# The experts' down products as three f16 products, their parts made on ScalarE and GpSimd

## The chip, the cores and the metric

One Trainium2 chip, all 8 cores. Each core runs the same program on its own 256 of the 2,048 tokens; there is no traffic between cores. The metric is the device time in microseconds of the slowest core. A core has the engines TensorE (PE), VectorE (DVE), ScalarE (ACT), GpSimd (POOL) and SyncE (SP, here the queue from which nearly all DMAs are issued); each works through its own list of instructions in order, and the engines meet only at semaphores.

## The reference

A transformer layer: attention with a learned bias, then a layer of eight experts. Every expert is computed for every token, and a routing weight, zero except for the best two, scales its output. Cut to the part that matters here:

```python
E, F, D = 8, 512, 128
x = x + attention(layernorm(x))
h = layernorm(x)
expert_mask = router(h)                     # [tokens, E], two of eight not zero
output = 0
for e in range(E):
    x12 = h @ W1[e] + b1[e]                 # 128 -> 1024
    x1, x2 = split(x12)
    g = x1 * gelu(x2)                       # 512 hidden values
    y = g @ W2[e] + b2[e]                   # 512 -> 128, the down product
    output += y * expert_mask[:, e]
x = x + output
```

## The kernel before

**The tokens.** A core's 256 tokens are two tiles of 128 (QT = 2). Attention goes in four units of 64 queries, each 16 steps over the keys. The router of tile 0 is computed beside attention; that of tile 1 can only be computed after the last unit, beside the experts. The work of tile 1's norms, router and weights is spread over the expert loop by a table of positions, LAST_AT, which says after which hidden step n each piece stands in its engine's list. Its two roots take twelve short dependent GpSimd instructions each (`improve_root_beside`, L174 to L180).

**The expert loop.** It has 64 hidden steps n = 0 to 63: tile t, expert e, quarter ft of the 512 hidden values (128 of them each), n = 4 (8t + e) + ft. With `to` = 8t + e there are 16 groups of four steps, called expert rounds below. Each step does:

- TensorE, `up(n)`: six f16 matmuls 128x128 by 128 columns, three for the gelu half and three for the other (W1 and the tokens are split in a high and a low f16 part, and the product of the low parts is left out). The two outputs lie in PSUM banks used in turn by three steps (PACE = 3).
- ScalarE, `gelu(n)` (L676): G from the first three.
- VectorE, `gated_hidden(n)` (L1016): `hid` = (other half + bias) times G, f32, in SBUF, two buffers by round.

and each round also does:

- TensorE, `down(to, ft)` (L1336), four per round: `hid` times W2, one f32 product of 128x128 by 128 each. An f32 product shows in the trace as two matmuls with two weight loads. The four of a round add up in the one bank SUM_BANK; the first of them waits (`pe.wait_ge(s["acc"], to)`) until VectorE has read the round before out of that bank. DOWN_AT says at which ft they stand: two after `up` with ft = 1 and two after that with ft = 2, for the round before.
- VectorE, `gather(to)` (L1029): reads the bank, scales by the routing weight, adds to the result. It stands after `gated_hidden` with ft = 2 and takes the round before.

**Before the loop.** GpSimd splits W1 expert by expert (`split_w1`, three passes over 128x1024 values: scale L511, round L513, subtract L515) into the room of used up probabilities. It ends with the roots of tile 1 and has nothing else in the loop. SyncE loads the raw W2 (L397) after the last piece of W1, in the half of `pst` whose readers are done, and then waits to store the result tiles.

The lines that say the order, in the expert loop of TensorE and VectorE:

```python
DOWN_AT = ((), (0, 1), (2, 3), ())
# TensorE
up(n)
if to > 0:
    for part in DOWN_AT[ft]: down(to - 1, part)
# VectorE
gated_hidden(n)
...                              # what LAST_AT puts here
if ft == FT - 2 and to > 0: gather(to - 1)
```

## Time and profile before

| what | value |
|---|---|
| runs | 236.69, 240.64 and 247.03 us, median 240.64 |
| profiled execution | 235.58 us; spans of the cores 231.1 to 233.8 us |
| slowest core | core 3, span 233.8 us; granted TensorE clock 0.955 to 0.978 over the cores |
| TensorE matmul | 203.1 us busy (87%), 2870 instructions |
| VectorE | 168.6 us busy (72%), 391 |
| ScalarE | 142.6 us busy (61%), 227 |
| GpSimd | 99.0 us busy (42%), 96 |

All rows are of core 3. The times are us from the start of the span. The last fifth of the span, from about 189 us, is the expert loop. In the groups of instructions, "xcount" is how many there were, then their total, the mean in ns, and the idle time of the engine just before them with what ended it. In a timeline, a row begins with start and duration, and rows of one kind that follow each other are merged.

### The profile page before, as it was taken

How to read it: one execution, taken by the hardware profiler on the slowest of the kernel's cores; microseconds unless marked ns; L12 is line 12 of the kernel's file. 1: busy time of each engine (PE TensorE's matmuls, PEld its weight loads, DVE VectorE, ACT ScalarE, POOL GpSimd, SP SyncE). 2: the span in 40 equal slices, each digit the busy share in tenths (PEclk: the TensorE clock that was granted, in tenths of full speed). 3: DMA queues.
4: the chain of work that ended last, by engine and by line, in shares of the span. 5: the costliest groups of instructions: out<-in, count | busy, mean ns of one | idle time of the engine just before them, and what ended most of it. 6: DMA issues, size and time to landing. Idle time of an engine off the chain costs nothing.

```text
span 233.8 us, 6943 instructions; the slowest of 8 cores (231.1 to 233.8 us)
## 1 busy us (share of the span) xinstructions
PE 203.1 (87%) x2870; PEld 136.6 (58%) x2870; DVE 168.6 (72%) x391; ACT 142.6 (61%) x227; POOL 99.0 (42%) x96
## 2 busy tenths in 40 slices
PE   0089947799787999799999899999899989999995
PEld 0067314424234565566656566567577769998994
DVE  0797829668987989987599885696761457778663
ACT  2026991977565768568755655558677675555562
POOL 8910157083909994700379109998400003210000
PEclk9999997679999999999999999999999999999999
DMA  5700399008830884078897781437800000000000
GB/s 117 241 0 1 71 134 87 3 11 140 151 59 3 128 145 92 3 113 130 123 222 149 127 215 47 154 94 206 228 25 3 3 3 0 3 0 17 3 0 11
DMA packets 13615, 19.04 MB, mean 81 GB/s; under 512 B 4112, under 2 KB 6416, under 8 KB 13584
## 3 DMA queue, kind: packets, MB, share of 16 engines
q1 hardware_dynamic: 13440, 18.14, 39.4%
q10 hardware_dynamic: 144, 0.47, 1.1%
q8 instruction: 22, 0.36, 0.6%
q14 instruction: 9, 0.07, 0.1%
HBM read 8.45 MB, written 0.20 MB: 37 GB/s over the span
## 4 chain that ended last, share of the span: by engine, by line
PE 55%; DVE 30%; issue 7%; ACT 4%; DVEq 0%
DVE mx L832 9%; PE psO L1255 9%; PE psS L1230 9%; PE psM L1336 6%; PE psS L1242 5%; PE psM L1170 5%; PE psS L1323 4%; DVE mx L822 4%; PE psS L1154 4%; DVE mx L830 2%; DVE shpad L844 2%; PE psX L1170 2%; DVE hid L1016 2%; PE psM L1123 1%; PE psS L1141 1%
## 5 line engine op out<-in xcount | busy, mean ns | idle before, releaser
L628 ACT ACTIVATE xn<-psS 128x1024 f32<-128x1024 f32 x64 | 65.4, 1024 | 35.8 <-PE psS L1242 35.7
L832 DVE TENSOR_REDUCE mx<-psM 128x2 f32<-128x1024 f32 x38 | 46.6, 1225 | 14.0 <-PE psM L1170 13.3
L1255 PE MATMUL psO<-xn,V 128*17 128x128 f32 x1024 | 40.4, 275 | 0.1
L1170 PE MATMUL psM<-kst,qb 64*128 64x512 f16 x108 | 25.5, 393 | 8.9 <-DVE mx L822 4.2
L468 POOL TENSOR_TENSOR pp<-prob,pp 128x2048 f16<-128x2048 f32 (+1 forms) x5 | 16.9, 3378 | 33.3 <-DVE pp L817 26.8
L1255 PEld LDWEIGHTS psO<-xn,V 128*17 128x17 f32 x1024 | 22.5, 96 | 12.7 <-issue 9.8
L1230 PE MATMUL psS<-acur,pst 128*128 128x128 f16 x384 | 29.5, 220 | 0.0
L1230 PEld LDWEIGHTS psS<-acur,pst 128*128 128x128 f16 x384 | 22.2, 98 | 8.5 <-issue 6.3
L822 DVE TENSOR_REDUCE mx<-psM 128x1 f32<-128x512 f32 x32 | 20.5, 685 | 7.9 <-PE psM L1170 7.5
L1242 PE MATMUL psS<-qb,kst 64*128 64x128 f16 x512 | 25.4, 219 | 0.0
L1336 PE MATMUL psM<-pst,hid 128*128 128x128 f32 x128 | 21.1, 289 | 0.8 <-DVE xs L1029 0.5
L676 ACT ACTIVATE G<-psS,b1s 128x128 f32<-128x128 f32 x43 | 15.5, 367 | 10.3 <-DVE hid L1016 5.6
L1323 PE MATMUL psS<-xp,prob 128*128 128x128 f16 x258 | 20.1, 219 | 0.0
L458 POOL TENSOR_TENSOR prob<-prob,ex 128x1024 f32<-128x1024 f32 x6 | 14.1, 2353 | 12.5 <-ACT ex L555 12.5
L1016 DVE SCALAR_TENSOR_TENSOR hid<-psS,b1s,G 128x128 f32<-128x128 f32 x43 | 14.6, 348 | 6.2 <-ACT G L676 5.4
L1170 PEld LDWEIGHTS psM<-kst,qb 64*128 64x128 f16 x108 | 6.2, 94 | 21.0 <-DVE mx L822 13.3
L1242 PEld LDWEIGHTS psS<-qb,kst 64*128 64x128 f16 x512 | 14.5, 94 | 6.7
L1336 PEld LDWEIGHTS psM<-pst,hid 128*128 128x128 f32 x128 | 16.7, 191 | 1.5 <-issue 1.1
L1323 PEld LDWEIGHTS psS<-xp,prob 128*128 128x128 f16 x258 | 16.7, 98 | 0.8 <-issue 0.2
L174 POOL TENSOR_TENSOR newton<-rstd 128x1 f32<-128x1 f32 x6 | 1.2, 193 | 33.4 <-DVE rstd L160 33.1
L1154 PE MATMUL psS<-xT,dJb 128*128 128x512 f32 x24 | 14.6, 720 | 0.0
L830 DVE TENSOR_REDUCE mx<-psX 128x1 f32<-128x512 f32 x20 | 13.6, 681 | 0.0
(207 smaller groups left out, 334.0 us busy)
## 6 DMA issues: line engine op xcount, KB each, us to landing
pst<-pp SPq DMA_DIRECT2D x48, 128.0 KB, 3.7
ex<-pp SPq DMA_DIRECT2D x16, 128.0 KB, 4.0
xs<-w SPq DMA_DIRECT2D x4, 512.0 KB, 4.5
xT<-w SPq DMA_DIRECT2D x4, 512.0 KB, 5.6
kst<-pst SPq DMA_DIRECT2D x12, 128.0 KB, 4.5
xs<-x SPq DMA_DIRECT2D x4, 256.0 KB, 7.5
cst<-consts SPq DMA_DIRECT2D x1, 560.0 KB, 7.3
cst<-consts ACTq DMA_DIRECT2D x1, 456.5 KB, 5.6
```

What stands on the lines that cost most here:

```text
L628: nc.scalar.activation(ET[:, k % 2, :], psS[:, k % 2, :], ACT.Exp).then_inc(s["exps"], 1)
L822: nc.vector.reduce_max(mx[:, m:m + 1], psM[:, m % 2, :], AX_X).then_inc(s["mxused"], 1)
L830: nc.vector.reduce_max(mx[:, job.m:job.m + 1], psX[:, :], AX_X).then_inc(s["mxused"], 1)
L832: nc.vector.reduce_max(mx[:, job.m:job.m + 2], psM[:, :, :], AX_X).then_inc(s["mxused"], 2)
L1016: nc.vector.scalar_tensor_tensor(hid[:, to % 2, ft, :], banks[X1_BANKS[n % PACE]][:, 0:P], b1s[:, e, ft:ft + 1], G[:, n % PACE, :], ALU.ad ...
L1154: nc.tensor.matmul(banks[row % 4], dJb[:, r, :], xT[:, cols(c)], start=True, stop=True).then_inc(s["b_ps"], 1)
L1170: nc.tensor.matmul(out, qb[side, n, gr].rearrange("p z i -> p (z i)"), kst[side, gr, cols(c)], start=True, stop=True).then_inc(s["mxs"], 1)
L1230: nc.tensor.matmul(score_bank(k, v).rearrange("p (h i) -> p h i", h=HPS)[:, :, i * IB:(i + 1) * IB], stacks[t, c][:, b, jj * P:(jj + 1) * ...
L1242: ins = nc.tensor.matmul(score_bank(k, v)[:, gr * P:(gr + 1) * P], kst[side, gr, j * P:(j + 1) * P], qb[side, n, gr].rearrange("p z i -> p ...
L1255: ins = nc.tensor.matmul(psO[32 * r:32 * r + VW, a * P:(a + 1) * P], V[:, j, at, :], ET[:, k % 2, at * P:(at + 1) * P], start=j == 0 and a ...
L1323: ins = nc.tensor.matmul(banks[bank][:, 0:P], w1p[:, e, wpart, here], xp[:, xpart, t, :], start=k == 0, stop=k == 2)
L1336: ins = nc.tensor.matmul(banks[SUM_BANK][:, 0:P], hid[:, to % 2, ft, :], w2s[:, e, ft, :], start=ft == 0, stop=ft == FT - 1)
```

## The change

The down product is computed like the up product, as three f16 products: high hidden by high W2, high by low, low by high, all into the same bank, so that each `down` now issues twelve matmuls' worth per round in place of eight f32 ones (three for each of four parts). For this:

- GpSimd splits W2 after W1, 24 instructions over 128x512 values (`split_w2`: scale into a free buffer, round, subtract; the parts land where the raw W2 was). The first `down` waits for all of it. Routing weights are divided by the scale twice.
- For each round, ScalarE rounds the 128x512 hidden values to f16 (`high_hidden`), after `gelu` of the next round's first step, and before what LAST_AT puts at that step; GpSimd subtracts to get the low part (`low_hidden`). The two roots on GpSimd now stand between these, before the low parts of rounds 2 and 5.
- `down` lags two rounds behind `up` (it was one), and stands after `up` with ft = 0 and ft = 1. It waits for GpSimd's low part. `gather` lags two rounds and stands after `gated_hidden` with ft = 3. Two rounds of `down` and `gather` follow after the last step (it was one).
- `gated_hidden` waits for the low part of two rounds earlier before it overwrites a buffer, where it waited for the down product.

```diff
-        w2s = pst[:, 1]...rearrange("p (e n d) -> p e n d", e=E, n=FT)
+        w2s = pst[:, 1]...rearrange("p (e n) -> p e n", e=E)
+        w2p = pst[:, 1]...rearrange("p (e a n d) -> p e a n d", e=E, a=2, n=FT)
+        hp = sb("hp", [P, 2, 2, FT, P], F16, ctx)
...
+                def split_w2(e):
+                    raw = w2f[e % len(w2f)]
+                    flat = w2p[:, e].rearrange("p a n d -> p a (n d)")
+                    if e == 0:
+                        pool.wait_ge(s["w2_in"], 16)
+                        pool.wait_ge(s["w_lo"], E)
+                    nc.gpsimd.tensor_scalar(raw, w2s[:, e, :], WSCALE, 1.0, ALU.mult, ALU.mult).then_inc(s["w2_sc"], 1)
+                    pool.wait_ge(s["w2_sc"], e + 1)
+                    nc.gpsimd.tensor_copy(flat[:, 0, :], raw).then_inc(s["w2_hi"], 1)
+                    pool.wait_ge(s["w2_hi"], e + 1)
+                    nc.gpsimd.tensor_tensor(flat[:, 1, :], raw, flat[:, 0, :], ALU.subtract).then_inc(s["w2_lo"], 1)
+
+                def low_hidden(to):
+                    pool.wait_ge(s["hd_hi"], to + 1)
+                    if to >= 2:
+                        pool.wait_ge(s["yps"], to - 1)
+                    nc.gpsimd.tensor_tensor(hp[:, to % 2, 1], hid[:, to % 2], hp[:, to % 2, 0],
+                                            ALU.subtract).then_inc(s["hd_lo"], 1)
...
-                for roots in ("rs1", "hrs1"):
-                    improve_root_beside(nc, pool, s[roots], g, QT - 1)
+                for e in range(E):
+                    split_w2(e)
+                for to in range(QT * E):
+                    if to == ROOT_FREE[0]:
+                        improve_root_beside(nc, pool, s["rs1"], g, QT - 1)
+                    if to == ROOT_FREE[1]:
+                        improve_root_beside(nc, pool, s["hrs1"], g, QT - 1)
+                    low_hidden(to)
...
+                def high_hidden(to):
+                    act.wait_ge(s["hd"], FT * (to + 1))
+                    if to >= 2:
+                        act.wait_ge(s["yps"], to - 1)
+                    nc.scalar.copy(hp[:, to % 2, 0], hid[:, to % 2]).then_inc(s["hd_hi"], 1)
...
                 for n in range(HIDDEN):
                     gelu(n)
+                    if n >= FT and n % FT == HIGH_AT:
+                        high_hidden(n // FT - 1)
                     if n in beside:
...
-                        dve.wait_ge(s["yps"], to - 1)
+                        dve.wait_ge(s["hd_lo"], to - 1)
...
-                    if ft == FT - 2 and to > 0:
-                        gather(to - 1)
-                gather(QT * E - 1)
+                    if ft == GATHER_AT and to > 1:
+                        gather(to - 2)
+                for to in range(QT * E - 2, QT * E):
+                    gather(to)
...
-                    pe.wait_ge(s["hd"], FT * to + ft + 1)
+                    if ft == 0:
+                        pe.wait_ge(s["hd_lo"], to + 1)
                     if to == 0 and ft == 0:
-                        pe.wait_ge(s["w2_in"], 16)
+                        pe.wait_ge(s["w2_lo"], E)
...
-                    ins = nc.tensor.matmul(banks[SUM_BANK][:, 0:P], hid[:, to % 2, ft, :], w2s[:, e, ft, :],
-                                           start=ft == 0, stop=ft == FT - 1)
+                    for k, (hpart, wpart) in enumerate(((0, 0), (0, 1), (1, 0))):
+                        ins = nc.tensor.matmul(banks[SUM_BANK][:, 0:P], hp[:, to % 2, hpart, ft, :], w2p[:, e, wpart, ft, :],
+                                               start=ft == 0 and k == 0, stop=ft == FT - 1 and k == 2)
...
-                    if to > 0:
+                    if to > 1:
                         for part in DOWN_AT[ft]:
-                            down(to - 1, part)
+                            down(to - 2, part)
...
-B2_BEFORE = (LAST_AT["add_b2"] - 2) // FT
-
-DOWN_AT = ((), (0, 1), (2, 3), ())
+GATHER_AT = 3
+B2_BEFORE = (LAST_AT["add_b2"] - GATHER_AT - 1) // FT - 1
+HIGH_AT = 0
+ROOT_FREE = (2, 5)
+
+DOWN_AT = ((0, 1), (2, 3), (), ())
```

## Rows read from the trace of the kernel before

**Rows 1.** The chain that ended last, 186 us to the end, shares by line.
```profile
by line: PE psM L1336 27.9%; PE psS L1323 20.9%; DVE hid L1016 7.3%; PE psO L1323 5.8%; issue 5.7%; PE psM L1323 5.6%; ACT G L676 3.1%; DVE xs L1029 3.0%; ACT xn L628 2.2%; PE psX L1276 1.3%; PE psO L1255 1.3%; PE psM L1304 1.0%; DVE att L8
```
**Rows 2.** One round: stretch, length; busy (count) of PE, PEld, DVE, ACT, POOL; PEclk; DMA.
```profile
221.62:223.96 2.34, 2.34 (x35) 2.32 (x32) 1.63 (x6) 1.41 (x4) 0.00 (x0) 1.00 0.03 7
```
**Rows 3.** TensorE's timeline in such a round.
```profile
221.12 0.66 PE L1336 MATMUL psM<-pst,hid 128*128 128x128 f32 x4
221.62 0.33 PE L1323 MATMUL psO<-xp,prob 128*128 128x128 f16 x3
...
222.45 0.83 PE L1323 MATMUL psS<-xp,prob 128*128 128x128 f16 x12
```
**Rows 4.** The timeline of the last hidden step and what follows it, all engines.
```profile
229.47 0.50 PE L1323 MATMUL psS<-xp,prob 128*128 128x128 f16 x6
229.48 0.35 DVE L1016 SCALAR_TENSOR_TENSOR hid<-psM,b1s,G 128x128 f32<-128x128 f32 x1 [0.49 <-ACT G L676]
229.75 0.34 DVE L1029 SCALAR_TENSOR_TENSOR xs<-psM,down_wts,xs 128x128 f32<-128x128 f32 x1
229.84 0.37 ACT L676 ACTIVATE G<-psS,b1s 128x128 f32<-128x128 f32 x1 [0.47 <-DVE hid L1016]
...
230.23 1.13 PE L1336 MATMUL psM<-pst,hid 128*128 128x128 f32 x8 [0.26 <-DVE xs L1029]
230.31 0.35 DVE L1016 SCALAR_TENSOR_TENSOR hid<-psS,b1s,G 128x128 f32<-128x128 f32 x1 [0.22 <-ACT G L676]
231.40 0.35 DVE L1029 SCALAR_TENSOR_TENSOR xs<-psM,down_wts,xs 128x128 f32<-128x128 f32 x1 [0.74 <-PE psM L1336]
```
**Rows 5.** TensorE's timeline, a down product that came late.
```profile
213.45 0.68 PE L1336 MATMUL psM<-pst,hid 128*128 128x128 f32 x4 [0.28 <-DVE xs L1029]
```
**Rows 6.** Groups of ScalarE's instructions, by shape.
```profile
L628 ACT ACTIVATE xn<-psS 128x1024 f32<-128x1024 f32 x64 | 65.4, 1024 | 35.8 <-PE psS L1242 35.7
L648 ACT CAST xp<-xT 128x128 f16<-128x128 f32 x2 | 0.6, 298 | 0.1
```
**Rows 7.** Groups of GpSimd's instructions, by shape.
```profile
L515 POOL TENSOR_TENSOR prob<-xs,prob 128x1024 f16<-128x1024 f32 x4 | 8.5, 2130 | 0.3
L475 POOL TENSOR_TENSOR qb<-qud,zm 128x512 f16<-128x512 f16 x4 | 5.1, 1286 | 11.2 <-DVE qud L769 11.2
L513 POOL CAST prob<-xs 128x1024 f16<-128x1024 f32 x4 | 4.2, 1040 | 0.3
L432 POOL TENSOR_SCALAR wqs<-cst 128x512 f32<-128x512 f32 x1 | 0.6, 617 | 0.1
```
**Rows 8.** The load of W2: SyncE's timeline, and the DMA issue with its us to landing.
```profile
157.96 0.81 SPq L397 DMA_DIRECT2D pst<-w x1
...
pst<-w SPq DMA_DIRECT2D x1, 0.5 KB, 13.4
```
**Rows 9.** Timelines at the start of the loop: VectorE, ScalarE, TensorE.
```profile
191.29 0.60 DVE L1016 SCALAR_TENSOR_TENSOR hid<-psS,b1s,G 128x128 f32<-128x128 f32 x2
...
191.38 0.26 ACT L641 COPY attT<-psX 64x128 f32<-64x128 f32 x1 [0.54 <-PE psX L1269]
...
196.32 0.33 PE L1323 MATMUL psO<-xp,prob 128*128 128x128 f16 x3
```
**Rows 10.** GpSimd's timeline: first and last of a root's twelve instructions.
```profile
195.21 0.19 POOL L174 TENSOR_TENSOR newton<-rstd 128x1 f32<-128x1 f32 x1 [28.66 <-DVE rstd L160]
...
198.22 0.19 POOL L180 TENSOR_TENSOR rstd<-rstd,newton 128x1 f32<-128x1 f32 x1
```
**Rows 11.** VectorE's timeline: first and last of the three steps of `normalize_router`.
```profile
206.07 0.32 DVE L919 TENSOR_SCALAR hr<-hr,mv,rstd 128x64 f32<-128x64 f32 x1 [0.27 <-POOL rstd L180]
...
206.68 0.23 DVE L923 TENSOR_TENSOR hr<-hr,cst 128x64 f32<-128x64 f32 x1
```
**Rows 12.** The columns of rows 2, for two stretches before the attention steps.
```profile
42.00:45.00 3.00, 2.47 (x8) 1.45 (x9) 2.53 (x5) 3.00 (x4) 0.00 (x0) 0.67 0.02 5
...
72.00:75.00 3.00, 2.29 (x37) 1.23 (x37) 1.88 (x2) 1.44 (x3) 3.00 (x2) 1.00 0.03 5
```

More of the change, by code:

```diff
@@ L258, in layer @@
         hid = sb("hid", [P, 2, FT, P], F32, ctx)
+        hp = sb("hp", [P, 2, 2, FT, P], F16, ctx)
         w1p = prob[:, :, :, :, :].rearrange("p t c r k -> p (t c r k)").bitcast(F16).rearrange(
             "p (e a n) -> p e a n", e=E, a=2)
-        w2s = pst[:, 1].rearrange("p b k -> p (b k)").bitcast(F32).rearrange("p (e n d) -> p e n d", e=E, n=FT)
+        w2s = pst[:, 1].rearrange("p b k -> p (b k)").bitcast(F32).rearrange("p (e n) -> p e n", e=E)
+        w2p = pst[:, 1].rearrange("p b k -> p (b k)").rearrange("p (e a n d) -> p e a n d", e=E, a=2, n=FT)
         w1raw = [xs[:, T - 2 * F // D:, :].rearrange("p t d -> p (t d)"), xT[:, S - 2 * F:]]
+        w2f = [raw[:, a * FT * D:(a + 1) * FT * D] for raw in w1raw for a in range(2)]
         names = ["first", "later", "bn", "rs", "xn", "tr", "xt", "kc", "kh", "kl", "units", "w_small", "w_q",
@@ L269, in layer @@
                  "exps", "av", "osb", "o_ps", "den", "att", "attb", "aT_ps", "aT", "y_ps", "bo", "y", "st",
-                 "w1_in0", "w1_in1", "w2_in", "w_sc", "w_hi", "w_lo", "b1_sc", "xn2", "xt2_ps", "xt2", "x_hi", "x_lo", "h_ps",
+                 "w1_in0", "w1_in1", "w2_in", "w_sc", "w_hi", "w_lo", "w2_sc", "w2_hi", "w2_lo", "hd_hi", "hd_lo", "b1_sc", "xn2", "xt2_ps", "xt2", "x_hi", "x_lo", "h_ps",
                  "gelu_exp", "hT_ps", "hT", "l_ps", "sig", "wd", "wT_ps", "wT", "b2_ps", "b2_in", "x2ps", "x1ps", "gl", "hd",
@@ L396, in _ @@
                 sp.wait_ge(s["scores"], 2 * T)
-                sp.dma_start(w2s, w2.rearrange("e (n p) d -> p e n d", p=P)).then_inc(s["w2_in"], 16)
+                sp.dma_start(w2s.rearrange("p e (n d) -> p e n d", n=FT), w2.rearrange("e (n p) d -> p e n d", p=P)).then_inc(s["w2_in"], 16)
                 for t in range(QT):
@@ L703, in _ @@
                     gelu(n)
+                    if n >= FT and n % FT == HIGH_AT:
+                        high_hidden(n // FT - 1)
                     if n in beside:
                         beside[n](UNITS - 1 if n == LAST_AT["copy_transposed"] else QT - 1)
+                high_hidden(QT * E - 1)
             @block.vector
@@ L997, in weigh @@
                     dve.wait_ge(s[f"w{t}"], 1)
-                    nc.vector.tensor_scalar(down_wts[:, t, :], wts[:, t, :], 1.0 / WSCALE, None, ALU.mult).then_inc(s["wd"], 1)
+                    nc.vector.tensor_scalar(down_wts[:, t, :], wts[:, t, :], 1.0 / (WSCALE * WSCALE), None, ALU.mult).then_inc(s["wd"], 1)
                 def copy_weights(t):
@@ L1431, in _ @@
                     up(n)
-                    if to > 0:
+                    if to > 1:
                         for part in DOWN_AT[ft]:
-                            down(to - 1, part)
+                            down(to - 2, part)
                     if n in beside:
                         beside[n](UNITS - 1 if n == LAST_AT["out_transpose"] else QT - 1)
-                for part in range(FT):
-                    down(QT * E - 1, part)
+                for to in range(QT * E - 2, QT * E):
+                    for part in range(FT):
+                        down(to, part)
 def x_view(x):
```

## The prediction, on record before the changed kernel was run

> **What bounds the kernel now.** I went first to the chain that ended last, then to the table of busy time by stretch, then to the timelines. From 189 us on the chain runs mostly over TensorE, and the down product has the largest share of it [rows 1]. In a late expert round, where tile 1's router no longer disturbs, TensorE is busy for all of its 2.34 us, weight loads for 2.32, VectorE for 1.63 and ScalarE for 1.41; GpSimd does nothing, and the clock is granted in full [rows 2]. So TensorE sets the pace of such a round. Its timeline gives the prices [rows 3]: four entries of the f32 down product take 221.12 to 221.62, 0.125 us each; the twelve f16 matmuls take 0.83 with the 0.22 of the last one's own length, so (0.83 - 0.22) / 11 = 0.056 us each. Check: 8 x 0.125 + 24 x 0.056 = 2.34.
>
> **The gain on TensorE.** A round's down product goes from 8 x 0.125 = 1.00 us to 12 x 0.056 = 0.67. TensorE's own work falls to 36 x 0.056 = 2.01 us per round, 0.33 less, and 16 x 0.33 = 5.3 us in all. This is worth that much only while TensorE has no wait. The f16 price comes from matmuls that each load new weights, as the new ones do. The Trainium skill, TensorE: Matmul & The Clock Gate, section Back-to-back issue gap, gives about 81 ns per matmul in a stream of weight load and matmul with 128 columns; by it the twelve would take 0.97 us and the gain would vanish. By that figure a round of before would take 2.94 us, and the trace shows 2.34 [rows 2], so the trace disagrees, and I stay with 0.056.
>
> **The wait that the new order makes.** Call P the start of `up` for the last step of a round (ft = 3). The last hidden step shows the delays behind it [rows 4]: P = 229.47; G starts at 229.84, P + 0.37; the hidden value at 230.31, P + 0.84. A gather queued behind a hidden value starts 0.27 after it (229.48 to 229.75) and takes 0.34; the down product that waited for it starts at 230.23, 0.14 after its end. The same release stands at an earlier place, where TensorE waited 0.28 for the gather [rows 5].
>
> The bank of the down sums is single, and `gather` now stands right behind the ft = 3 hidden value, while the down product that needs its bank stands right behind the next `up`. So that down product starts at P + 0.84 + 0.27 + 0.34 + 0.14 = P + 1.59. TensorE has had only two `up` to do until then, 12 x 0.056 = 0.67: it stands for 0.9 us. From there come down (0.33), `up`, down, `up` (0.33 each), and then the next P: 1.33 later. The round is 1.59 + 1.33 = **2.93 us** (2.92 before rounding), against the 2.34 of before and the 2.01 of TensorE's work. Before, between the hidden value with ft = 2 and the down product there were four `up`, counting that step's own, and half a down product: 4 x 0.33 + 0.50 = 1.83 us against the same 1.59, so the wait was covered. The gain of 0.33 per round turns into a loss of 0.59.
>
> **The new work beside it.** ScalarE's copy of 128x512: between 0.30 for 128 columns and 1.02 for 1024 [rows 6] lies 0.61. It starts when the ft = 3 hidden value is done, P + 1.2, and ends at P + 1.85; the next G is due at P + 1.59 + 0.33 + 0.37 = P + 2.29. Free, covered by TensorE's wait; without that cover ScalarE would have 1.41 + 0.61 = 2.02 of work in a round of 2.01, and cost up to a few tenths. GpSimd's subtraction of 128x512: half of 2.13 is 1.07, and the slowest two-input one of that size took 1.29 [rows 7]; I take 1.15, near the half, since it is the same operation. It ends at P + 3.1; its down product is due at P + 2.93 + 1.59 = P + 4.5. Covered by 1.4 us.
>
> **W2.** The load is issued at 157.96 and lands 13.4 us later, 171.4 [rows 8], after the last W1 piece. Per expert: scale 0.62, round about 0.6 (half of 1.04 and a fixed part), subtract 1.15, gaps 0.1 [rows 7]: 2.5 us, times 8 is 20. It ends at 191.3 (with 1.29 for the subtraction 192.5). The first down product is due at about 194.3. Covered by 3 us, which is thin.
>
> **The start of the loop.** Rounds 0 and 1 issue no down product inside them, which frees TensorE of two pairs (1.0 us) before the twelfth step. Against this, the first `high_hidden` stands ahead of `copy_transposed` on ScalarE and waits for the fourth hidden value, done at about 191.6; the copy that was made at 191.38 [rows 9] comes at 192.3, 0.9 later, and with it the output projection that TensorE waits for. Going through the steps, the twelfth starts at about 195.7, where it was 196.32 [rows 9]: -0.6.
>
> **The 13 rounds from there to the last P**, 229.47 before [rows 4, 9]: 33.15 us then, 13 x 2.93 = 38.1 now, +4.9 (this 33.15 held some side work that is now counted anew). Tile 1's norms and router sit on VectorE between hidden values, and now every delay of an ft = 3 gather moves the round. (a) The first root starts behind the low part of round 1, at about 197.2; its twelve steps last 3.2 [rows 10], to 200.4, where `normalize_tokens` was due at about 198.8: +1.6. (b) The low tokens, router statistics and variance at steps 16 to 18, about 0.8. (c) The second root, behind round 4's low part, ends about 0.5 after its taker is due, and the taker is three steps of 206.07 to 206.91, 0.84 [rows 11], of which about half found slack: +0.95. (d) `rank` directly ahead of a gather +0.55, compare +0.27, weights 0.1, transpose 0.1, `add_b2` ahead of a gather 0.3: +1.3. Together **+4.7**; between 0 (all covered) and 8, if the pieces also delay TensorE's part.
>
> **The tail.** Before, from the last P to the end of the last gather 231.75 - 229.47 = 2.28 us [rows 4]. Now: hidden value done P + 1.19, copy 0.61, subtraction 1.15, three semaphores together about 0.3, twelve matmuls 0.67 and 0.17 for the last to end, gather 0.35: P + 4.4. **+2.1**, nothing beside it.
>
> **Sum.** -0.6 + 4.9 + 4.7 + 2.1 = +11.1 us on the profiled execution's 235.58 (span 233.8 and 1.8 around it): 246.7. The lowest of the three runs is 236.69, 1.1 above the profiled one, the median 240.64 is 5.1 above. I name the time on the lowest, 246.7 + 1.1 = **248**; on the scale of the median it would be 252.
>
> **Rivals.**
>
> 1. *TensorE stays the bound* (the other side, not slower). It needs the gather's result back within 0.67 us of P. Then the 16 rounds give back 5.3, the tail takes 2.1: 232.4 on the profiled execution, 233.5 on the lowest run; the point from which it decides: a round is that delay plus 1.33, so with a delay above 1.0 the round is longer than the 2.34 of before, and below 1.0 shorter. For it: before, the same kind of order left TensorE full [rows 2]. Against it: each link of 1.59 us is a row [rows 4]. Chance 0.10, values from 229 to 238.
> 2. *GpSimd late.* If its work takes twice as long beside VectorE, W2 is ready at 171.4 + 40 = 211, and the first down product is 17 us late: 265. Each us past 194.3 counts in full. The rows of W1's split, made beside VectorE's maxima, all have the same length (8.5 us for four [rows 7]). Chance 0.04.
> 3. *The clock.* TensorE would be busy for about 2.2 of 2.93 us. The stretches of before show three quarters busy at the full grant, 2.4 GHz, in one, and in the other, eight long matmuls with a grant of 0.67, part of the stretch at 1.2 GHz, after an engine that stood [rows 12]. At 1.2 GHz a round has 24 x 0.056 = 1.34 more: 13 x 1.4 = 18, time 266. Chance 0.03.
> 4. *The wider matmul spacing.* The Trainium skill's 81 ns would make a round 1.59 + 24 x 0.081 = 3.53 instead of 2.93, eight us more: 256. Chance 0.02.
>
> **The numbers.** The gather loop has 0.81; its own range is 242 (no side work shows) to 253 (all of it, and the lift of the runs). From the bounds of W2, of the side work and of the scale of the runs, and half of rival 1's upper end, the range is 239 to 257. About 2% is what can be told from no change here, 4.7 us. Slower by more than that: 0.80 of the forecast's 0.81 and the 0.09 of rivals 2 to 4, 0.89. Rival 1's 0.10 splits in 0.04 faster and 0.06 within 2%; with the forecast's other 0.01 that is 0.07 within.
>
> **What would show it.** A late round of 2.93 us with TensorE idle for 0.8 to 0.9 of it, released by the gather (L1029's successor) at the first down product; f16 down matmuls 0.056 apart; ScalarE's copy near 0.61, GpSimd's near 1.15; W2's last part before 193; the last round's down product released by GpSimd, and 4.4 us from the last P to the end of the last gather. If late rounds take 2.0 to 2.3 us, the loop is wrong; if TensorE waits for the low part, GpSimd's price is; if the first down product waits past 195, W2's.

## The result and the profile after

The changed kernel takes 256.76 us, the median of six runs (254.91 to 263.79), against 236.81 of before in as many. The ratio is 1.084 (1.079 to 1.089), slower by 19.95 us. In some executions the cores of one die show a lower granted clock and the time is some per cent longer, as in the 263.79 here; the ratios leave those out. The profiled execution took 257.35 us where before took 235.58, 21.8 more. The forecast had 11.1 more.

The page of the kernel after, its span and the busy times:

```profile
span 255.6 us, 7156 instructions; the slowest of 8 cores (245.5 to 255.6 us)
...
PE 206.7 (81%) x2934; PEld 136.7 (53%) x2934; DVE 179.4 (70%) x391; ACT 151.9 (59%) x243; POOL 136.3 (53%) x136
```

The spans of the cores now spread over 10 us; before they spread over 2.7. The instructions of VectorE are 391 in both, and yet it is 10.8 us busier (179.4 for 168.6): instructions have become longer. That line points at a cost that the forecast did not have.

**The 21.8 us in four stretches.** They are measured between the slowest cores, core 6 after and core 3 before. P is the start of `up` for the last step of a round, as in the prediction.

| stretch | before | after | difference | forecast |
|---|---|---|---|---|
| start of the span to the first `up` | 186.85 | 194.83 | +8.0 | 0 |
| first `up` to P of round 2 | 9.47 | 8.91 | -0.6 | -0.6 |
| the 13 rounds to the last P | 33.15 | 45.14 | +12.0 | +9.6 |
| last P to the end of the last gather | 2.28 | 4.69 | +2.4 | +2.1 |

**A late round** lasts 2.93 us. The view by stretches of the kernel after, core 6 (columns as in [rows 2]), one late round and then the five-microsecond slices from 175 us on, ahead of the expert loop:

```profile
242.01:244.94 2.93, 2.17 (x40) 2.03 (x37) 1.55 (x5) 2.02 (x5) 1.16 (x1) 1.00 0.00 0
175.00:180.00 5.00, 3.96 (x88) 2.72 (x80) 4.76 (x8) 1.72 (x2) 4.70 (x7) 1.00 0.02 3
180.00:185.00 5.00, 1.67 (x21) 1.05 (x22) 3.87 (x6) 2.23 (x4) 4.70 (x7) 0.57 0.00 0
185.00:190.00 5.00, 5.00 (x65) 3.33 (x62) 2.15 (x5) 1.87 (x3) 4.70 (x7) 0.50 0.00 0
```

In the late round TensorE is busy for 2.17 of 2.93 us at the full clock, where it had no gap before [rows 2]. The timeline of that round shows what it waits for:

```profile
242.69 0.83 PE L1361 MATMUL psS<-xp,prob 128*128 128x128 f16 x12
...
244.13 0.34 DVE L1066 SCALAR_TENSOR_TENSOR xs<-psM,down_wts,xs 128x128 f32<-128x128 f32 x1
244.25 0.62 ACT L729 CAST hp<-hid 128x512 f16<-128x512 f32 x1 [0.15 <-DVE hid L1053]
...
244.62 0.49 PE L1376 MATMUL psM<-pst,hp 128*128 128x128 f16 x6 [0.76 <-DVE xs L1066]
...
244.94 1.16 POOL L537 TENSOR_TENSOR hp<-hid,hp 128x512 f16<-128x512 f32 x1 [1.77 <-ACT hp L729]
```

The twelve matmuls of the first row are the gelu halves of the last two steps; the seventh, six times 0.056 later at 243.03, is P. The gather starts at 244.13, P + 1.10. TensorE stands for 0.76 us and starts the down product at 244.62, 0.49 after the gather's start (0.34 and 0.15), at P + 1.59. The copy on ScalarE ends at P + 1.84 and GpSimd's subtraction at P + 3.07. Some of the waits of the kernel after: us in total, how often, and the longest:

```profile
PE psM L1376 <- DVE xs L1066: 11.0, 14, 2.1
...
PEld psM L1376 <- POOL hp L537: 1.5, 2, 0.9
```

TensorE waits 14 times for a gather, 11.0 us in all. Its weight loads wait twice for GpSimd by the profile, once in the tail; the other one, at 205.31, comes 0.4 us after GpSimd's end (203.77 + 1.15) and 0.12 after the end of a gather (204.85 + 0.34), so there the gather was the last. GpSimd's result is late in the tail alone.

**The start.** VectorE's timeline there, core 6 after, tile 0's router:

```profile
171.00 0.22 DVE L939 TENSOR_TENSOR hr<-psM,cst 128x64 f32<-128x64 f32 x1 [2.26 <-PE psM L1325]
...
174.50 1.02 DVE L137 SCALAR_TENSOR_TENSOR rstd<-newton,rstd 128x1 f32<-128x1 f32 x1
...
176.81 1.25 DVE L956 TENSOR_SCALAR hr<-hr,mv,rstd 128x64 f32<-128x64 f32 x1
...
179.38 1.20 DVE L966 TENSOR_TENSOR hu<-hr 128x64 f32<-128x64 f32 x1
...
183.67 0.67 DVE L980 TENSOR_TENSOR hg<-hr,hu 128x64 f32<-128x64 f32 x1
```

And GpSimd's, of which the subtractions (L531) matter, with the first and the last row of W2's split:

```profile
170.46 0.62 POOL L527 TENSOR_SCALAR xs<-pst 128x512 f32<-128x512 f32 x1 [4.04 <-DMA pst<-w]
...
174.34 1.16 POOL L531 TENSOR_TENSOR pst<-xs,pst 128x512 f16<-128x512 f32 x1
...
176.85 1.16 POOL L531 TENSOR_TENSOR pst<-xT,pst 128x512 f16<-128x512 f32 x1
...
179.35 1.15 POOL L531 TENSOR_TENSOR pst<-xT,pst 128x512 f16<-128x512 f32 x1
...
189.40 1.16 POOL L531 TENSOR_TENSOR pst<-xT,pst 128x512 f16<-128x512 f32 x1
```

Three of VectorE's instructions stand beside a subtraction, and each ends with it or up to 0.08 us later: 175.52 beside 175.50, 178.06 beside 178.01 (the two started within 0.04 of each other), 180.58 beside 180.50. One of them works on one column. The step at L956 took 0.31 before and the one at L966 0.23. GpSimd's rows beside them are not longer than its others. So the two engines aren't both slowed: here the one holds the other. From the router's first row to its last (L939 to L980) 13.3 us pass; before, the same stretch was 170.75 to 178.11, 7.4. Over the eight cores it is 9.0 to 13.3 us after and 7.4 to 8.4 before, and the loop starts 17.1 to 23.8 us after the router's first row where it started 16.1 to 17.2 after it; the core with the shortest router (4) has the 17.1 and the one with the longest (6) the 23.8.

ScalarE and TensorE then stop behind the router, in the order of their lists. From ScalarE's and TensorE's timelines, core 6 after:

```profile
181.87 0.26 ACT L682 ACTIVATE hu<-hu 128x64 f32<-128x64 f32 x1 [4.73 <-DVE hu L970]
...
177.45 0.63 PE L1293 MATMUL psO<-xn,V 128*17 128x128 f32 x16
...
183.09 1.06 PE L1293 MATMUL psO<-xn,V 128*17 128x128 f32 x16 [4.13 <-ACT xn L656]
```

A small step of the router stands in ScalarE's list ahead of the attention's activations (L656), so ScalarE stood for 4.73 us and TensorE behind it for 4.13. After this stop the same sixteen matmuls take 1.06 us where they took 0.63, and the slice from 185 to 190 has a granted clock of 0.50, 1.2 GHz, with TensorE busy throughout. Before, all three slices have 1.00 and TensorE busy for 5.00, 5.00 and 4.85. The 0.57 of the slice ahead of it is a mean; while TensorE worked in that slice, from 183.09 on, it was 0.50 too. Busy time times clock gives 3.96 + 1.67 x 0.50 + 5.00 x 0.50 = 7.3 us of full-speed work in those 15 us, against 14.85: 7.6 less, nearly the whole 8.0 by which the loop starts later. 4.2 of it is standing time (14.85 - 10.63 busy) and 3.3 the clock.

**The tail**, core 6 after:

```profile
250.80 1.16 POOL L537 TENSOR_TENSOR hp<-hid,hp 128x512 f16<-128x512 f32 x1 [1.77 <-ACT hp L729]
...
252.01 1.17 PE L1376 MATMUL psM<-pst,hp 128*128 128x128 f16 x12 [0.71 <-POOL hp L537]
...
253.22 0.35 DVE L1066 SCALAR_TENSOR_TENSOR xs<-psM,down_wts,xs 128x128 f32<-128x128 f32 x1 [1.52 <-PE psM L1376]
```

The last product starts when GpSimd is done. Its twelve matmuls take 1.17 us here, with a granted clock of 0.64 over 252.0 to 253.3, after TensorE had stood for 0.71; on core 0 they take 0.84, and the tail is 4.36 us there.

### The profile page after: what moved, and what is told of

Same layout as the page of the kernel before. It is cut to its first block, busy times and chain, and to the rows that moved or that the text cites. A ratio compares the mean times of both kernels' runs of the same rounds, so it can differ in the third digit from the quotient of the medians.

```text
span 255.6 us, 7156 instructions; the slowest of 8 cores (245.5 to 255.6 us)
## 1 busy us (share of the span) xinstructions
PE 206.7 (81%) x2934; PEld 136.7 (53%) x2934; DVE 179.4 (70%) x391; ACT 151.9 (59%) x243; POOL 136.3 (53%) x136
## 4 chain that ended last, share of the span: by engine, by line
PE 50%; DVE 29%; issue 8%; ACT 5%; POOL 3%; POOLq 0%; DVEq 0%; ACTq 0%
PE psO L1293 8%; PE psS L1268 8%; DVE mx L869 7%; PE psM L1208 5%; PE psS L1280 5%; PE psS L1361 4%; PE psM L1376 4%; DVE mx L859 4%; PE psS L1192 4%; DVE mx L867 2%; DVE rstd L137 2%; PE psX L1208 2%; PE psM L1161 1%; DVE newton L133 1%; PE psS L1179 1%
## 5 line engine op out<-in xcount | busy, mean ns | idle before, releaser
L656 ACT ACTIVATE xn<-psS 128x1024 f32<-128x1024 f32 x64 | 65.2, 1023 | 38.0 <-PE psS L1280 37.8
L1293 PE MATMUL psO<-xn,V 128*17 128x128 f32 x1024 | 41.7, 282 | 4.3 <-ACT xn L656 4.1
L537 POOL TENSOR_TENSOR hp<-hid,hp 128x512 f16<-128x512 f32 x16 | 18.5, 1156 | 36.7 <-ACT hp L729 36.7
L1268 PE MATMUL psS<-acur,pst 128*128 128x128 f16 x384 | 30.8, 226 | 0.0
L1268 PEld LDWEIGHTS psS<-acur,pst 128*128 128x128 f16 x384 | 23.2, 101 | 8.8 <-issue 6.5
L1376 PE MATMUL psM<-pst,hp 128*128 128x128 f16 x192 | 16.7, 228 | 11.7 <-DVE xs L1066 11.0
L1053 DVE SCALAR_TENSOR_TENSOR hid<-psS,b1s,G 128x128 f32<-128x128 f32 x43 | 14.7, 348 | 13.1 <-ACT G L704 10.7
L1361 PE MATMUL psS<-xp,prob 128*128 128x128 f16 x258 | 21.6, 228 | 0.2
L1376 PEld LDWEIGHTS psM<-pst,hp 128*128 128x128 f16 x192 | 12.4, 102 | 14.0 <-issue 12.4
L1361 PEld LDWEIGHTS psS<-xp,prob 128*128 128x128 f16 x258 | 17.3, 103 | 0.9 <-issue 0.5
```

What stands on the lines that cost most here:

```text
L537: nc.gpsimd.tensor_tensor(hp[:, to % 2, 1], hid[:, to % 2], hp[:, to % 2, 0], ALU.subtract).then_inc(s["hd_lo"], 1)
L656: nc.scalar.activation(ET[:, k % 2, :], psS[:, k % 2, :], ACT.Exp).then_inc(s["exps"], 1)
L1268: nc.tensor.matmul(score_bank(k, v).rearrange("p (h i) -> p h i", h=HPS)[:, :, i * IB:(i + 1) * IB], stacks[t, c][:, b, jj * P:(jj + 1) * ...
L1293: ins = nc.tensor.matmul(psO[32 * r:32 * r + VW, a * P:(a + 1) * P], V[:, j, at, :], ET[:, k % 2, at * P:(at + 1) * P], start=j == 0 and a ...
L1361: ins = nc.tensor.matmul(banks[bank][:, 0:P], w1p[:, e, wpart, here], xp[:, xpart, t, :], start=k == 0, stop=k == 2)
L1376: ins = nc.tensor.matmul(banks[SUM_BANK][:, 0:P], hp[:, to % 2, hpart, ft, :], w2p[:, e, wpart, ft, :], start=ft == 0 and k == 0, stop=ft ...
```

## The experiments

Two theories stood at first. **Holding:** a GpSimd instruction that reads SBUF keeps a VectorE instruction waiting that reads both inputs from SBUF, and some with one; W2's split does this to the router, `low_hidden` to tile 1's norms. **Lateness:** the parts of W2, or the whole of the new order, come late as such, or the start was late through the load, the clock or the larger program. Beside them the round's own law, delay of the gather plus what stands between it and the next P, was tested. Each experiment's ratio is to the kernel before on the same chip, with its 95% interval; a point below is one per cent of the kernel before, and the changed kernel stands 8.4 points above it.

**Where the down product stands.** In the changed kernel the four parts are moved to later steps:

```diff
-DOWN_AT = ((0, 1), (2, 3), (), ())
+DOWN_AT = ((), (0, 1), (2, 3), ())      # e1_down12
+DOWN_AT = ((), (), (0, 1), (2, 3))      # e2_down23
```

> The changed kernel with the down products moved back to behind the steps with ft = 1 and 2 (two each); gather stays behind ft = 3. Theory A (a round is as long as the way from the ft = 3 step through G, hidden value and gather to the down product that needs the bank, 1.59 us, plus what TensorE still has to do from there to the next such step): behind the down product's start come two pairs of down products and one up, 1.00 us, so late rounds last 1.59 + 1.00 = 2.59 us instead of 2.93, and the time falls by 13 x 0.34 = 4.4 us against the changed kernel. Rival B (the rounds are as long as ScalarE's and GpSimd's new work makes them): rounds stay at 2.93 us and the time stays.

> The changed kernel with the down products moved to behind the steps with ft = 2 and 3 (two each). Theory A: three ups and one pair of down products now cover the 1.59 us, TensorE has no wait, late rounds last its own work, 2.01 us (up to 2.3 if ScalarE's 2.02 us of work gets in the way), and the time falls by 13 x 0.6 to 0.9 = 8 to 12 us against the changed kernel. Rival B (ScalarE and GpSimd set the round): 2.93 us as before, time unchanged.

Measured: 254.05 us, 1.074 (1.067 to 1.082), and 250.73 us, 1.057 (1.048 to 1.066). The late rounds last 2.59 and 2.01 us. A late round of the second one, by stretches:

```profile
229.00:231.01 2.01, 2.01 (x40) 2.01 (x38) 1.52 (x6) 1.71 (x6) 1.16 (x1) 1.00 0.00 0
```

TensorE is full again, at 36 x 0.056 = 2.01. The f16 product is as fast as priced, and the length of a late round was the order's doing alone. The whole time fell by less than expected: 0.9 points, some 2.2 us, where 4.4 had been expected, and 2.7 points, some 6.4 us, where it had been 8 to 12. The 13 intervals from gather to gather, which were 44.8 us together in the mean of the cores, fall to 41.8 and 37.7. On core 6, in the second of the two, six of the 13 intervals lose 0.9 to 1.0 us and the eighth 0.9; the others, with tile 1's side work, go both ways: the fourth grows from 4.2 to 5.3, the fifth falls from 4.35 to 2.5.

**W2's split.** It is taken out of the changed kernel in one experiment (the down product reads an old tile in place of W2's parts), and put into the kernel before in another, where it writes to a spare tile that nobody reads and nobody waits for:

```diff
# e3_nosplit, on the kernel after
-                for e in range(E):
-                    split_w2(e)
-                            pe.wait_ge(s["w2_lo"], E)
+                            pe.wait_ge(s["w2_in"], 16)
# e4_before_split, on the kernel before, behind W1's split and ahead of tile 1's roots
+                for e in range(E):
+                    split_w2(e)         # into spare
```

> The changed kernel without the split of W2 (GpSimd's 24 instructions left out; the down products read the old keys in place of W2's parts, so the output is not the layer's). Theory C (GpSimd's instructions hold up those of VectorE that read two SBUF inputs or copy within SBUF, so the router of tile 0 comes late, attention's last steps wait for it, and the clock falls in that gap): the first up of the experts comes at about 184 to 187 us as before the change, not at 185 to 195, and the time falls by 5 to 8 us; rounds stay 2.93. Rival D (the start is late for another reason: the clock falls by itself with the denser f16 work, or the load of W2 disturbs): the start stays at 189 to 195 us and the time within 1 us.

> The kernel before with only the split of W2 added on GpSimd behind that of W1 (parts written to a spare tile that nobody reads; loop, down products and roots as before). Theory C: the first up of the experts comes 4 to 8 us later than before the change, VectorE's small two-input instructions between 170 and 190 us take 0.5 to 1.2 us in place of 0.16 to 0.23, and the time rises by 4 to 8 us, with rounds of 2.34 us; tile 1's first root comes a little later, if at all. Rival D: time as before within 1 us, since nothing else was changed and GpSimd was idle there.

Measured: 250.10 us, 1.056 (1.049 to 1.063), so without the split 2.7 points go; and 242.86 us, 1.027 (1.022 to 1.033), so the split alone costs the kernel before 2.7 points. Both ways it is about 6.4 us. Nobody waits for its parts in the second one. Tile 1's roots stand behind it there, but the first eight intervals from gather to gather keep their 20.6 us. So it isn't its lateness. In the first the loop starts at 183.3 to 187.5 over the cores and in the second at 187.9 to 194.2; rounds stay at 2.93 and 2.34. The kernel before with the split, core 6:

```profile
175.00:180.00 5.00, 2.22 (x48) 1.52 (x45) 4.79 (x7) 0.40 (x1) 4.70 (x7) 1.00 0.01 3
180.00:185.00 5.00, 3.07 (x41) 2.02 (x45) 2.54 (x4) 2.50 (x5) 4.70 (x7) 0.63 0.00 0
185.00:190.00 5.00, 5.00 (x66) 3.44 (x58) 1.87 (x10) 1.90 (x2) 1.51 (x2) 0.50 0.02 3
...
175.39 1.25 DVE L935 TENSOR_SCALAR hr<-hr,mv,rstd 128x64 f32<-128x64 f32 x1
```

It is the picture of the kernel after: VectorE busy for 4.79 of 5 us with seven instructions, TensorE standing, and then the clock at 0.50.

**GpSimd busy, but reading nothing.** At the same place in the kernel before, 24 memsets of 128x1024 f16 in place of the split:

```diff
# e9_before_fill
+                    for k in range(3):
+                        nc.gpsimd.memset(spare[:, :, :]..., 1.0).then_inc(s["w2_sc"], 1)
+                        pool.wait_ge(s["w2_sc"], 3 * e + k + 1)
```

> The kernel before with 24 GpSimd memsets of 128x1024 f16 at the place where e4 had the 24 instructions of W2's split: GpSimd is as busy there, but only writes. Theory C (what holds VectorE is GpSimd reading beside its two-input instructions): VectorE's two-input instructions of the router take their 0.16 to 0.23 us, only tensor_scalar within SBUF may be held, the experts start within 1 us of before, and the time is within 1.5 us of the kernel before, where e4 was 6.5 us above. Rival G (a busy GpSimd or the wait behind W2's load delays the start, whatever it does): 4 to 7 us above before, as e4.

Measured: 237.63 us, 1.004 (0.999 to 1.008), no change, and the loop starts at 182.8 to 187.5. Core 6:

```profile
175.00:180.00 5.00, 5.00 (x116) 3.53 (x114) 2.74 (x9) 3.79 (x5) 4.71 (x6) 1.00 0.01 3
...
174.48 0.81 DVE L932 TENSOR_SCALAR hr<-hr,mv,rstd 128x64 f32<-128x64 f32 x1
...
175.84 0.22 DVE L942 TENSOR_TENSOR hu<-hr 128x64 f32<-128x64 f32 x1
```

GpSimd is as busy, 4.71 of 5 us, TensorE has its 5.00 and the clock 1.00. VectorE's two-input steps keep their 0.22; only the one-input step is held, at 0.81, until 0.05 after the end of the memset beside it (174.29 to 175.24). So it isn't GpSimd's activity, or its longer list, that costs the 6.4 us; what e4's instructions did and these don't is read.

**The disputed cost by itself.** A small program that computes nothing of the layer: VectorE runs nine kinds of 128x128 f32 instructions four times each, alone, beside GpSimd's 128x512 subtraction, beside its scaling and beside its memset:

```diff
# e8_share
+ for k in range(26): nc.gpsimd.tensor_tensor(c, src, b, ALU.subtract)           # 1152 ns each
+ for k in range(48): nc.gpsimd.tensor_scalar(c, src, 2.0, 1.0, ALU.mult, ALU.mult)  # 626
+ for k in range(48): nc.gpsimd.memset(c, 1.0)                                   # 530
+ ... beside: tensor_tensor, tensor_scalar, scalar_tensor_tensor, reduce_max, reciprocal
```

> Not the layer: a measurement of the disputed cost by itself. VectorE runs nine kinds of small instructions (128x128, f32) in turn, first alone, then while GpSimd runs 128x512 subtractions of two SBUF inputs, then one-input scalings, then memsets that only write. Theory E/C: instructions with two SBUF inputs (tensor_tensor, scalar_tensor_tensor) and the f32 tensor_scalar within SBUF wait for the end of a running GpSimd instruction (mean 0.3 us alone, 0.6 to 1.3 beside subtractions, at most 0.6 beside scalings); with one operand in PSUM, and the reductions, nothing changes; beside memsets the two-input ones are free. Rival F: all kinds within 10% of their time alone.

Measured (115.52 us for the whole). The groups of VectorE's instructions, the first three alone, the others beside the subtraction:

```profile
L96 DVE SCALAR_TENSOR_TENSOR r_stt<-u,v 128x128 f32<-128x128 f32 x4 | 1.2, 292 | 0.1
L100 DVE TENSOR_TENSOR r_ptt<-ps,v 128x128 f32<-128x128 f32 x4 | 1.2, 291 | 0.1
L94 DVE TENSOR_SCALAR r_ts<-u 128x128 f32<-128x128 f32 x4 | 0.9, 226 | 0.1
...
L96 DVE SCALAR_TENSOR_TENSOR r_stt<-u,v 128x128 f32<-128x128 f32 x4 | 5.0, 1261 | 0.1
L94 DVE TENSOR_SCALAR r_ts<-u 128x128 f32<-128x128 f32 x4 | 4.5, 1113 | 0.1
L92 DVE TENSOR_TENSOR r_tt<-u,v 128x128 f32<-128x128 f32 x3 | 3.0, 987 | 0.1
L102 DVE SCALAR_TENSOR_TENSOR r_pstt<-ps,w,v 128x128 f32<-128x128 f32 x4 | 1.4, 351 | 0.1
```

Two inputs from SBUF: 292 becomes 1261 ns, 291 becomes 987 (three of the four; the fourth began 0.15 us before the first subtraction and took 291). One input from SBUF in `tensor_scalar`: 226 becomes 1113. With one of two inputs in PSUM (351 and 291), `tensor_scalar` from PSUM (291), the reductions (286 and 292) and the reciprocal (953): no change beside any of the three. Beside the scaling the figures were 726, 291 and 522; beside the memset 292, 292 and 261. GpSimd's means were 1152, 626 and 530. The 726 is above the 0.6 us that had been expected beside scalings. All these are prices of this order of instructions: a held one ends 0.08 to 0.15 us after the GpSimd instruction beside it, so what it loses depends on how early in that instruction it comes. This is also why the loop's own VectorE steps, `gated_hidden` and `gather`, aren't held: each has an operand in PSUM (their rows read 0.34 to 0.35 as in [rows 4]).

The Trainium skill, SBUF — State Buffer, section Who interferes with whom, says that VectorE and GpSimd share one pair of SBUF ports under an exclusive lock, kept for the whole instruction, and that a VectorE instruction with two SBUF inputs contends with a GpSimd instruction that reads SBUF and not with one that only writes. By that rule the trace agrees: 292 to 1261 ns beside the subtraction, 292 to 292 beside the memset. One figure seems to stand apart: beside the scaling, which reads SBUF, `tensor_tensor` kept its 291 ns in all four, while in the layer such a step took 0.57 us beside the scaling (L958 at 178.09, core 6 after) for 0.22. The timeline settles it. The layer's step began inside a running scaling (from 177.97); all four of the small program's began ahead of one, three of them by 0.05 us, and in those three it was the scaling that grew, to 0.72 us for 0.62. The same is seen in the layer, where a step and a subtraction began together (core 1 of the kernel after):

```profile
176.20 0.23 DVE L958 TENSOR_TENSOR hr<-hr,cst 128x64 f32<-128x64 f32 x1
176.20 1.24 POOL L531 TENSOR_TENSOR pst<-xs,pst 128x512 f16<-128x512 f32 x1
```

So GpSimd can be held too, but it loses little, 0.08 us here, as VectorE's steps are short. The start times alone don't decide who is held: L956 on core 6 began 0.04 ahead of its subtraction and was held all the same.

**What is left in the loop.** Both repairs together, and then the same with the low part of the hidden values cut to one column (the rest of that tile is filled once), so that GpSimd's list is as long but its work is gone:

```diff
# e5_nosplit_down23: e3 and e2 together
# e6_nolow: e5, and
-                    nc.gpsimd.tensor_tensor(hp[:, to % 2, 1], hid[:, to % 2], hp[:, to % 2, 0],
+                    nc.gpsimd.tensor_tensor(hp[:, to % 2, 1, 0, 0:1], hid[:, to % 2, 0, 0:1], hp[:, to % 2, 0, 0, 0:1],
```

> The changed kernel with both cures: no split of W2 (left out; the old keys stand in for its parts, so the output is not the layer's) and the down products behind ft = 2 and 3. If the order of bank and gather (A) and the split's hold on VectorE (C) are two separate losses, the gains add: start at 184 to 187 us, late rounds 2.01 us, about 8 + 6 = 14 us below the changed kernel, some 242 to 244 us, still 2 to 3% above the kernel before; what is left must lie in tile 1's side work (27 us for the first eight rounds of gathers against 21 before) and the tail (2.1). If they are one loss seen twice, the time stays near 250.

> e5 with the low part of the hidden values reduced to one column (GpSimd's 16 subtractions of 128x512 become 128x1; the rest of the low part is a constant, so the output is not the layer's). Theory E (in the loop, too, GpSimd's subtraction delays the roots behind it and holds VectorE's steps of the router): the first eight rounds between gathers sum to 20 to 23 us instead of about 27, no VectorE instruction of the router lasts 1 us, the tail shrinks by 1.0 us, and the time falls by 5 to 8 us against e5. Rival F (the side work is long because the shorter rounds leave it no cover; GpSimd's subtraction is beside the point): only the tail's 1 us and less than 1.5 us more.

Measured: 243.14 us, 1.025 (1.017 to 1.034), and 236.86 us, 1.001 (0.997 to 1.005). So `low_hidden` costs 2.5 points, 5.8 us, although in the first of the two no product inside the loop waited for its result. The first eight intervals from gather to gather sum to 26.8 us in the first and 21.9 in the second (core 6), and 20.6 in the kernel before (core 3). The tail, from the last P to the end of the last gather, was expected to lose 1.0 us with the subtraction and lost 0.18, 4.37 to 4.19 on core 6. Its last product now waits for the gather ahead of it, as two rounds of product and gather follow the last step:

```profile
229.20 0.83 PE L1378 MATMUL psM<-kst,hp 128*128 128x128 f16 x12 [0.54 <-DVE xs L1068]
```

The timeline of the first, core 7, at tile 1's normalization:

```profile
198.03 0.19 POOL L180 TENSOR_TENSOR rstd<-rstd,newton 128x1 f32<-128x1 f32 x1
198.17 1.15 POOL L537 TENSOR_TENSOR hp<-hid,hp 128x512 f16<-128x512 f32 x1
198.25 1.15 DVE L927 TENSOR_SCALAR xn<-xs,mv,rstd 128x128 f32<-128x128 f32 x1 [1.80 <-POOL rstd L180]
...
199.46 0.33 PE L1319 MATMUL psX<-cst,xn 128*128 128x128 f32 x1 [2.81 <-DVE xn L927]
```

The normalization waits for the root's last step, and the next subtraction stands right behind that step in GpSimd's list; GpSimd is first by 0.08 us, and the normalization, with 1.15 us, ends 0.08 behind it, while TensorE stands.

**The subtraction behind the normalization.** Two waits make GpSimd let VectorE go first:

```diff
# e7_guard: e5, and behind tile 1's first and second root
+                        pool.wait_ge(s["xn2"], QT)
+                        pool.wait_ge(s["h1"], 6)
```

> e5 with two waits more on GpSimd: after each of tile 1's roots it waits until VectorE has taken it (normalize_tokens; the three steps of normalize_router) before it starts its next subtraction. Theory E: in the kernels so far that subtraction starts right as the root is done and keeps VectorE's normalize until its end, 1.15 us for an instruction of 0.35; with the wait it takes 0.35, and each of the two places gets 0.8 to 1.1 us shorter: 1.5 to 2.2 us less than e5, although a wait was added. Rival F: no change, or up to 1 us more for the later low parts.

Measured: 241.09 us, 1.018 (1.010 to 1.025). The timeline at the same place, core 0:

```profile
199.41 0.19 POOL L180 TENSOR_TENSOR rstd<-rstd,newton 128x1 f32<-128x1 f32 x1
199.63 0.34 DVE L929 TENSOR_SCALAR xn<-xs,mv,rstd 128x128 f32<-128x128 f32 x1 [1.82 <-POOL rstd L180]
200.03 0.33 PE L1321 MATMUL psX<-cst,xn 128*128 128x128 f32 x1 [2.02 <-DVE xn L929]
200.06 1.16 POOL L537 TENSOR_TENSOR hp<-hid,hp 128x512 f16<-128x512 f32 x1 [0.46 <-DVE xn L929]
```

The normalization has 0.34 us, and the two intervals fall from 4.86 to 4.05 and from 5.24 to 4.45, 0.8 each, as the holding theory wants. The whole fell by 0.8 points, some 1.8 us, within what was expected, but the intervals of the two ratios overlap. The profiled cores don't all gain: on cores 2, 4 and 7 the fifth interval grows from 2.5 to 4.0 or 4.1, and the first eight intervals together fall by 0.7 us in the mean of the eight cores, 27.3 to 26.6. So that the held instructions get their time back is shown, what it is worth to the whole is not. The rest of `low_hidden`'s 5.8 us, some 4.0, isn't taken apart; the roots still start behind a subtraction of 1.16 us, and the tail has 0.18 of it.

**The layer with what was learnt.** The changed kernel, W2's split in place, with the later down product and the two waits; and the same with W2 loaded ahead of W1's last three pieces, so that its split can end earlier:

```diff
# e10_real
-DOWN_AT = ((0, 1), (2, 3), (), ())
+DOWN_AT = ((), (), (0, 1), (2, 3))
+                        pool.wait_ge(s["xn2"], QT)
+                        pool.wait_ge(s["h1"], 6)
# e11_early: e10, and
+                        if (t, c) == (1, 1) and b in (2, 5):
+                            load_w1(2 if b == 2 else 3)
-                for e in range(2, E):
+                for e in range(4, 5):
                     ...                  # W2's load stands here
+                for e in range(5, E):
+                    load_w1(e)
```

> The changed kernel, whole, with what the runs pointed to: down products behind ft = 2 and 3 (e2) and GpSimd's two waits behind the roots (e7). Additive losses: e2 stood 5.7% above before, and the two waits give 1.6 us more: 248 to 249 us, late rounds 2.01, start still at 186 to 195 us. If the gains overlap: 250 or more.

> e10 with GpSimd's idle time before the experts filled: W1's third and fourth expert are loaded between the stacks of the last probabilities, W2 before W1's last three, so that GpSimd ends the split of W2 at about 177 us instead of 187 to 190. Theory C: fewer of tile 0's router steps meet it (those before 177 only), TensorE's gap before the experts shrinks, and the time falls by 2 to 4 us against e10, to 244 to 247 us. Rival: the earlier split meets VectorE's other work (tile 0's residual, norms and root from 162 us on) just as hard, and nothing is gained.

Measured: 248.03 us, 1.041 (1.032 to 1.050), and 250.35 us, 1.051 (1.043 to 1.060). The second was a miss: its split was to end at about 177, but on core 6 it ended at 186.6 where it had ended at 190.6 in the first of the two. Nothing was gained, and what a split ended by 177 would give was not tested. VectorE's timeline of it, core 6:

```profile
174.67 0.23 DVE L945 TENSOR_TENSOR hr<-psM,cst 128x64 f32<-128x64 f32 x1 [1.70 <-PE psM L1331]
...
180.41 1.24 DVE L962 TENSOR_SCALAR hr<-hr,mv,rstd 128x64 f32<-128x64 f32 x1
```

This core's router started at 174.67, where it was 169.61 in the first of the two and 171.00 in the kernel after, and still lay beside the split. The earlier split may have held the VectorE work ahead of the router, but that this accounts for the delay is a reading of one core and not shown. How a core fares depends on how its router stands to its split. Core 4 of the kernel after shows the other end:

```profile
167.57 0.23 DVE L939 TENSOR_TENSOR hr<-psM,cst 128x64 f32<-128x64 f32 x1 [0.42 <-PE psM L1325]
...
170.62 0.32 DVE L956 TENSOR_SCALAR hr<-hr,mv,rstd 128x64 f32<-128x64 f32 x1
...
171.33 0.62 POOL L527 TENSOR_SCALAR xs<-pst 128x512 f32<-128x512 f32 x1 [4.46 <-DMA pst<-w]
```

Its router was through the roots and the normalization when the split began, 3.8 us after the router; this core's loop starts at 184.68, and the clock of its slices from 175 to 190 is 1.00. Core 6's split began 0.5 us ahead of its router, and its loop starts at 194.83. The metric takes the slowest core, so the worst meeting of eight counts. None of these versions is faster than the kernel before.

## Why the forecast came out as it did

- **Direction and order of the round: held.** Down at P + 1.59 (1.59 forecast), TensorE idle for 0.76 (0.8 to 0.9), round 2.93 (2.93). The gather released TensorE, the f16 matmuls are 0.056 apart, and the experiments with other places gave 2.59 by the same law and, once the chain was covered, TensorE's own 2.01. Rival 1, TensorE as the bound, is out, and so is rival 4: by the Trainium skill's 81 ns (TensorE: Matmul & The Clock Gate, section Back-to-back issue gap) a full round of 36 matmuls would be 2.9 us, and the trace shows 2.01.
- **Copy and subtraction: the prices held, the cover only half.** 0.62 and 1.16 us (0.61 and 1.15 forecast), and no round waited for them. But "covered" was said of their results alone. The subtraction also makes other work longer while it runs.
- **W2: this step failed.** The forecast gave it nothing, because its last part would be there at 191.3 and wasn't needed before 194.3. It was there at 190.6, 8 x 2.5 us as priced, and no product waited for it. Yet it cost 6.4 us by two experiments, and 8.0 on the slowest core, by holding tile 0's router on VectorE. I had weighed when it ends and not what it runs beside. Rival 2 looked for contention, but on the wrong side: it asked if GpSimd gets slower beside VectorE. Nine of the 64 subtractions of W2's split did, over the eight cores, by up to 0.09 us; VectorE's instructions did by up to 1.0 us each.
- **The clock, rival 3: right in kind, wrong in place.** The late rounds, with TensorE busy for three quarters, kept 1.00. The clock fell ahead of the loop, with a stop of 4.13 us, and cost about 3 us on core 6.
- **Start of the loop: held**, -0.56 for -0.6.
- **Side work: the term of 4.7 was too small**, it is 7.0 on core 6 (45.14 - 13 x 2.93) and 5.6 to 7.0 over the eight cores. Term (a), the first root, was 1.6 and its interval is 4.85, 1.9 above a plain round, of which 0.8 is the held normalization. Term (b) was 0.8 and is 0.5. For (c) and (d), 2.25 together, the four later intervals are 1.3, 1.4, 1.4 and 0.5 above, 4.6. They contain normalizing and comparing steps of two SBUF inputs. By the last two experiments on the loop, holding is part of it; how much of (d) it makes wasn't measured.
- **The tail: nearly held**, 4.36 to 4.69 for 4.4, and released by GpSimd as forecast. The excess on core 6 is the last twelve matmuls, 1.17 for 0.84 at a clock of 0.64. But the chain over copy and subtraction, to which the forecast gave all of the 2.1, is worth only 0.18 of it: without the subtraction the tail is 4.19, over the gather of the round before, a path that the forecast didn't have.
- **The sum**: 11.1 was forecast for 21.8. Of the missing 10.7, 8.0 is the later start of the loop behind W2's split (on these two cores; the experiments give the split 6.4 of the whole time), 2.4 the side work and 0.3 the tail. The price of a late W2 and of more side work was allowed for in the range; the holding, which is what cost, was in neither the sum nor the range. So it is luck that 256.76 still lies in 239 to 257, by 0.24 us: room left for other things took it in.

In percent of before, by the experiments: the split 2.7, the place of the down product 2.7, the low parts of the hidden values 2.5 (measured with the other two gone). With all three gone the kernel takes what the one before takes, though its late rounds are 0.33 us shorter: the first eight intervals are 1.3 us longer by the sums above, and the tail is 4.19 for 2.28.

## What to carry to other kernels

Work moved to an engine that idles isn't free just because its results are in time: ask also which VectorE instructions run beside it and whether they read two inputs, or a `tensor_scalar`'s one, from SBUF. Compare the length of VectorE's unchanged instructions before and after; a count that stays and a busy time that grows says it in one line. With a single accumulator bank, put its reader's release and the next writer at least the release chain apart in TensorE's list; here 1.59 us decided between rounds of 2.01 and 2.93.

## What was not expected of the hardware

- A VectorE instruction of one column (L137, 128x1) took 1.02 us beside GpSimd's subtraction, 0.16 otherwise. How long it is held depends on the other instruction, not on its own size.
- The holding is lopsided: a VectorE step lost up to 1.0 us beside a subtraction, while GpSimd's longest loss in W2's split was 0.09 (1.24 for 1.16), as VectorE's steps here take 0.2 to 0.3. The means hide it: GpSimd's 626 ns in the small program holds three scalings of 0.72 among 45 of 0.62 or 0.63.
- Even a memset, which reads nothing, held a one-input `tensor_scalar` in the router to 0.81 us (0.31 before). In the small program the mean was 261 ns for 226: one of the four began inside a memset and took 0.36, and the other three began 0.02 to 0.06 us before the end of one.
- After TensorE had stood for 4.13 us on core 6, the granted clock read 0.50 over the next full slice, with the engine busy all through it: sixteen matmuls took 1.06 for 0.63 us.
